# Expert rows sent from one copy, sixteen places for weights, and tiled expert products in groups of four

## The chip, the cores and the metric

The kernel runs on one core of one Trainium2 chip. The metric is the device time of one execution in microseconds. The kernel before takes 302.99 us, the median of three runs (302.73 to 303.29).

## What is computed

The reference takes x, two batches of 512 tokens with 256 channels, all in float32. It is a recurrent block followed by a mixture of experts, each added to x after a layer norm:

```python
x = x + _layernorm(attn(_layernorm(x)))     # gated complex running product over the 512 tokens
x = x + _layernorm(ffn(_layernorm(x)))
# ffn, for 1024 tokens, E=64 experts, hidden size I=176, K=6 chosen experts:
probs = softmax(x @ gate_w.T); topk_w, topk_idx = top_k(probs, 6)   # topk_w normalised
h = silu(x @ w1[e].T); y = h @ w2[e].T      # only the six chosen experts have weight
routed = sum over the six of topk_w * y
shared = (silu(g) * u) @ shared_down.T      # g, u = halves of x @ shared_gate_up.T
```

## The kernel before

The program has one instruction stream for each engine. All order between them is by semaphores written by hand. There are three stages.

**Start, the first block and the routing.** Tokens lie in eight chunks of 128. SyncE (SP) loads the inputs, writes empty rows to `x_slots` in HBM (64 experts, 128 rows each, a row is W = 264 floats: 256 of the token and a result row number in column 256), zeroes `y_rows` (L325), and loads the first eight pairs of expert weights. A pair is two experts' weights, 128 partitions by 1504 floats, in one DMA. TensorE does the products of the first block; the chunks go through normalising, turning (L685), the router's logits (L719), the choice of six experts (`choose`) and a place in each expert's list (`place`) in three units of 4, 2 and 2 chunks.

**Sends.** GpSimd (POOL) sends each chunk's rows to `x_slots`, one indirect DMA for each of the 48 (chunk, rank) pairs (L497), with at most two under way. The source is `xrow`, which holds six copies of each row, because each copy carries its own result row number; ScalarE makes five of them (`copy_rows`, L586) and GpSimd writes the numbers (`positions`, L435). Before the first send GpSimd waits for all empty rows and all zeroes of `y_rows`. Ranks are sent from the last to the first, and SP may load expert s's rows (L333) for s under 6 as soon as the ranks that can hold it have landed.

**Expert loop.** 66 steps s: 64 experts and two extra blocks for experts with over 128 tokens. Each step turns the rows with two transposes (`turn_rows`, L874), DVE copies them from PSUM (L1270), TensorE does `hidden` (L856 and L859), ScalarE the silu (L650, L651), TensorE does `output` (L866, L867), DVE copies the result (L1279) and GpSimd scatters it to `y_rows` (L521). The hidden size 176 is 128 and 48. The 48-row rests of the two experts of a pair share one block of 112 columns, so L859 and L867 compute both experts' rests each time although one is wanted. Weight pairs have 16 places, eight of them in the room of `xrow`, which is free only after the sends; pair q is loaded in the loop, one every second step.

**End.** SP loads the six results of each token from `y_rows`, TensorE and DVE sum them with the router's weights, then comes the last layer norm.

Of the kernel before, what the change touches and what calls it, by code (L numbers as in the profile page):

```python
# [21 lines left out]
def moe_block(nc, x, w_act, w_rec, w_val, gate, pairs, w12, w2b, sgu, sd_a, sd_b, out):  # L22
# [16 lines left out]
    NB = E + EXTRA  # L39
    X0 = E - 8  # L40
    W = C + 8
    YTRASH = TOPK * NTOK
    assert NT == 8 and KC == 2 and B == 2 and E % 2 == 0 and 0 < IR <= HALF and len(SC) == 3
# [5 lines left out]
    with ExitStack() as ctx:  # L49
# [3 lines left out]
        def sem(name):  # L53
# [33 lines left out]
        rows0 = sb("rows0", [P, TB * TOPK * W])  # L87
        rows1 = sb("rows1", [P, TB * TOPK * W])
        xrow = [r[:].rearrange("p (j k w) -> p j k w", j=TB, k=TOPK) for r in (rows0, rows1)]
        LOW = TOPK // 2  # L90
        ya = [r[:, NT * C * n:NT * C * (n + 1)].rearrange("p (c d) -> p c d", c=NT)
              for r in (rows1, rows0) for n in range(LOW)]
        yb = rows1[:, 0:2 * NT * C].rearrange("p (k c d) -> p k c d", k=2, c=NT)

        def scan_part(n, k):
            return rows1[:, B * T * n:B * T * (n + 1)].rearrange("p (k t) -> p k t", k=k)
# [37 lines left out]
        ext_a = sb("ext_a", [P, EXTRA, E])  # L134
        ext_b = sb("ext_b", [P, EXTRA, E])
        ext_m = sb("ext_m", [P, EXTRA, E])
# [7 lines left out]
        w_sb = sb("w_sb", [P, RING, PW])  # L144
        w_at = [w_sb[:, j, :] for j in range(RING)] + [r[:, PW * j:PW * j + PW] for r in (rows0, rows1) for j in range(4)]
        token_i = sb("token_i", [P, 16], I32)
        xT = sb("xT", [P, 2, KC, P])
        hT = sb("hT", [P, 2, P])
        hT_r = sb("hT_r", [P, 2, P])
        sq = work2[:].rearrange("p (b h) d -> p b (h d)", b=B).rearrange("p b (m t) -> p m b t", m=2)  # L150
        gsil = work2[:, 0:4, :].rearrange("p (a c) d -> p a (c d)", a=2)
        ow12, ow2b = w_sb[:, 1, 0:KC * I + C], w_sb[0:IR, 1, KC * I + C:KC * I + 2 * C]

        lg_b, rank_b, count_b = bank[4], bank[5], bank[7]
        x_b, h_b, y_b = (bank[5], bank[7]), bank[0:2], bank[2:4]
# [52 lines left out]
        copies_done = sem("copies_done")  # L208
        init_done = sem("init_done")
        sent_first = [[sem(f"sent_first{u}_{p}") for p in range(2)] for u in range(2)]  # L210
# [52 lines left out]
        def home(q):  # L263

            return q if q < 2 * RING else q % RING

        def loaded(q):

            return 16 * (1 + (q >= 2 * RING) + (q >= 3 * RING))
# [27 lines left out]
        def in_row(c):  # L297

            return xrow[c // TB][:, c % TB, 0, 0:C]
# [5 lines left out]
        def _(sp):  # L305
# [18 lines left out]
            for k in range(TOPK):  # L324
                sp.dma_start(yr[:, k], zeros[:].unsqueeze(1).to_broadcast([P, NT, C])).then_inc(init_done, 16)  # L325

            def load_pair(q):

                sp.dma_start(w_at[home(q)], pairs[q]).then_inc(w_ld[home(q)], 16)
# [5 lines left out]
            for q in range(RING):  # L335
                load_pair(q)
# [27 lines left out]
            for s in range(E - 8):  # L364
                if s == 12:
                    load_extra()
                sp.wait_ge(token_done, s + 1)
                load_rows(s + 8)
                if s % 2 and s < 6 * RING:
                    q = s // 2 + RING  # L370
                    if q >= 3 * RING:
                        sp.wait_ge(y_ps, 2 * (q - RING) + 2)
                    elif q >= 2 * RING:
                        sp.wait_ge(y_ps, 2 * (q - 2 * RING) + 2)
                    load_pair(q)
# [11 lines left out]
            with sp.If(sp.value_load(ext_i[0:1, 2 * EXTRA:2 * EXTRA + 1], min_val=0, max_val=1)):  # L387
                sp.wait_ge(y_ps, NB)
# [13 lines left out]
        def _(pool):  # L402
# [17 lines left out]
            pool.iota(empty_rows[:, :, C:C + 1].bitcast(I32), [[P, 8], [0, 1]], base=YTRASH, channel_multiplier=1  # L420
# [3 lines left out]
            pool.memset(hT_r[:], 0.0).then_inc(consts, 1)  # L424
# [8 lines left out]
            def positions(b):  # L433

                pool.memset(xrow[b][:, :, :, C + 1:], 0.0).then_inc(pos_done, 1)  # L435
                pool.iota(xrow[b][:, :, :, C:C + 1].bitcast(I32), [[1, TB], [NTOK, TOPK], [0, 1]], base=TB * b,
                          channel_multiplier=NT).then_inc(pos_done, 1)

            positions(0)
# [62 lines left out]
            pool.wait_ge(pos_done, 2)  # L502
            send(0)
            pool.wait_ge(pos_done, 4)
            send(1)
            send(2)
            for s in range(NB):
                if s == 4:
                    pool.wait_ge(ext_done, 1)
                    pool.wait_ge(y_mul, 4)  # L510
                    pool.memset(xz, 0.0).then_inc(pos_done, 1)
                    pool.wait_ge(pos_done, 5)
                    pool.iota(xz[:, :, C:C + 1].bitcast(I32), [[P, EXTRA], [0, 1]], base=YTRASH + 8 * P, channel_multiplier=1
# [436 lines left out]
        def _(dve):  # L950
# [314 lines left out]
            def take_rows(s):  # L1265

                dve.wait_ge(tx_ps, s + 1)
                if s >= 2:
                    dve.wait_ge(h_ps, s - 1)
# [125 lines left out]
```

## Time and profile before

| | |
|---|---|
| profiled execution, its time | 303.92 us |
| its span | 302.2 us |
| median of the runs | 302.99 us |
| mean granted TensorE clock | 0.908 |
| PE busy | 259.0 us (86%) |
| DVE busy | 175.8 us (58%) |
| POOL busy | 130.1 us (43%) |
| ACT busy | 106.9 us (35%) |
| bytes moved | 76.07 MB |

The profiled execution's span is 1.7 us under its own time, and its own time 0.9 us over the median. Busy time is not a bound by itself: matmuls are pipelined, and each stage has its own limit. A float32 matmul appears as two records (two passes), a transpose as one. "issue" in the chain of waits is time in which an engine waited for nothing that the profile shows.

### The profile page before, as it was taken

Reading aid. Unit: us, or ns where it says so; the run is one execution under the profiler, and the core shown is the slowest. Engines: PE = TensorE matmul, PEld = TensorE weight load, DVE = VectorE, ACT = ScalarE, POOL = GpSimd, SP = SyncE. Lnnn points to the kernel's source line nnn. Section 1 sums busy time; section 2 is a strip of 40 time slices with the busy share of each in tenths; the row PEclk is TensorE's granted clock in tenths of the full one; section 3 lists DMA queues with packets and bytes.
Section 4 is the critical chain, followed back from the end, with each engine's and each line's share of the span. In section 5 each row is a group of like instructions: output and inputs, shape, how many; then the busy total and the mean of one; then the engine's idle time right before and its main releaser. Section 6 shows DMA issues by size and latency. Waiting matters only on the chain.

```text
span 302.2 us, 4502 instructions
## 1 busy us (share of the span) xinstructions
PE 259.0 (86%) x1361; PEld 204.8 (68%) x1361; DVE 175.8 (58%) x599; ACT 106.9 (35%) x255; POOL 130.1 (43%) x166
## 2 busy tenths in 40 slices
PE   6759969494894599949999999999999999999990
PEld 6424758361353455838899999999999999963780
DVE  4439895899977648112677776344443344448184
ACT  2483661289012911251222222224444442220032
POOL 6008400003767576766674445554445554440000
PEclk9996997859596579986999999999999999999997
DMA  7999999993222222344899999996999942289613
GB/s 240 342 341 341 339 377 386 415 421 133 91 102 95 92 89 73 109 142 144 267 407 412 370 403 408 385 329 223 312 302 334 316 140 72 68 311 381 217 35 105
DMA packets 40858, 76.07 MB, mean 252 GB/s; under 512 B 4673, under 2 KB 30849, under 8 KB 40321
## 3 DMA queue, kind: packets, MB, share of 16 engines
q1 hardware_dynamic: 35264, 60.35, 57.8%
q0 software_dynamic: 5568, 15.42, 13.6%
q8 instruction: 12, 0.20, 0.3%
q14 instruction: 14, 0.11, 0.1%
HBM read 44.08 MB, written 31.67 MB: 251 GB/s over the span
## 4 chain that ended last, share of the span: by engine, by line
issue 25%; POOL 24%; DMA 21%; PE 17%; DVE 8%; ACT 3%; POOLq 0%; ACTq 0%; DVEq 0%
POOL y_rows L521 20%; DMA x_slots<-rows,slot_i 16%; PE bank L693 6%; POOL x_slots L497 3%; DMA rows<-y_rows 3%; PE bank L701 3%; DVE stats L968 2%; PE bank L710 2%; PE bank L906 2%; PE bank L933 1%; DMA y_rows<-zbuf,token_i 1%; PE bank L719 1%; PE bank L741 1%; DVE work L1321 1%; DMA x_sb<-x 1%
## 5 line engine op out<-in xcount | busy, mean ns | idle before, releaser
L521 POOL DMA_INDIRECT y_rows<-zbuf,token_i x66 | 63.9, 968 | 61.9 <-DVE zbuf L1279 60.7
L497 POOL DMA_INDIRECT x_slots<-rows,slot_i x48 | 47.8, 995 | 56.6 <-issue 39.9
L1279 DVE COPY zbuf<-bank 128x256 f32<-128x256 f32 x66 | 28.0, 425 | 65.0 <-PE bank L867 56.8
L650 ACT ACTIVATE hT<-bank 128x128 f32<-128x128 f32 x66 | 18.3, 278 | 91.7 <-PE bank L859 91.7
L1270 DVE COPY xT<-bank 128x256 f32<-128x256 f32 x66 | 27.4, 416 | 13.4 <-PE bank L874 13.3
L741 PE MATMUL bank<-x2nT,sgu_sb 128*128 128x512 f32 (+1 forms) x48 | 28.3, 744 | 5.7 <-DVE nt L1221 5.7
L856 PE MATMUL bank<-xT,w_sb 128*128 128x128 f32 x192 | 30.0, 280 | 0.0
L859 PE MATMUL bank<-xT,w_sb 128*112 128x128 f32 x192 | 29.7, 279 | 0.0
L866 PE MATMUL bank<-w_sb,hT 128*128 128x256 f32 x96 | 29.2, 386 | 0.0
L874 PE MATMUL bank<-ident,early 128*128 128x128 f32 x128 | 25.1, 277 | 4.7 <-DMA early<-x_slots 4.6
L867 PE MATMUL bank<-w_sb,hT_r 112*128 112x256 f32 x96 | 29.1, 385 | 0.0
L874 PEld LDWEIGHTS bank<-ident,early 128*128 128x128 f32 x128 | 17.9, 143 | 12.5 <-DMA early<-x_slots 4.5
L856 PEld LDWEIGHTS bank<-xT,w_sb 128*128 128x128 f32 x192 | 26.0, 196 | 0.1
L859 PEld LDWEIGHTS bank<-xT,w_sb 128*112 128x112 f32 x192 | 25.2, 183 | 0.0
L741 PEld LDWEIGHTS bank<-x2nT,sgu_sb 128*128 128x128 f32 (+1 forms) x48 | 10.7, 232 | 19.0 <-issue 12.3
L693 PE MATMUL bank<-early,attw 128*128 128x512 f32 x32 | 16.6, 678 | 6.0 <-ACT early L607 4.5
L867 PEld LDWEIGHTS bank<-w_sb,hT_r 112*128 112x128 f32 x96 | 18.6, 194 | 2.6
L530 ACT ACTIVATE rs<-ve 128x2 f32<-128x2 f32 (+1 forms) x12 | 2.4, 203 | 50.5 <-DVE ve L977 50.3
L651 ACT ACTIVATE hT_r<-bank 48x128 f32<-48x128 f32 x66 | 17.5, 265 | 0.8
L693 PEld LDWEIGHTS bank<-early,attw 128*128 128x128 f32 x32 | 6.8, 220 | 14.6 <-issue 14.6
L866 PEld LDWEIGHTS bank<-w_sb,hT 128*128 128x128 f32 x96 | 14.7, 194 | 0.2 <-ACT hT_r L651 0.2
L701 PE MATMUL bank<-attw,early 128*128 128x256 f32 x64 | 14.1, 379 | 0.0
(204 smaller groups left out, 451.1 us busy)
## 6 DMA issues: line engine op xcount, KB each, us to landing
w_sb<-pairs SPq DMA_DIRECT2D x24, 752.0 KB, 8.0
x_slots<-hidT SPq DMA_DIRECT2D x8, 1056.0 KB, 12.8
early<-x_slots SPq DMA_DIRECT2D x64, 132.0 KB, 5.9
y_rows<-zeros SPq DMA_DIRECT2D x6, 1024.0 KB, 10.9
rows<-pairs SPq DMA_DIRECT2D x8, 752.0 KB, 9.1
rows<-y_rows SPq DMA_DIRECT2D x4, 1024.0 KB, 7.0
rows<-y_rows SPq DMA_DIRECT2D x4, 512.0 KB, 6.0
y_rows<-zbuf,token_i POOLq DMA_INDIRECT x66, 5.6
```

Source lines behind the costliest of these rows:

```text
L497: pool.indirect_dma_start(x_slots, bass.IndirectOffsetOnAxis(ap=slot_i[:, c, k:k + 1], axis=0), xrow[c // TB][:, c % TB, k, :], None).then ...
L521: pool.indirect_dma_start(y_rows, bass.IndirectOffsetOnAxis(ap=token_i[:, s % 16:s % 16 + 1].bitcast(U32), axis=0), yS[:, s % 8, :], None) ...
L693: mm = pe.matmul(bank[4 + 2 * b + m][:], wact_sb[:, k, m, :], xnT[:, k % KC, b, late:late + T], start=(k == 0), stop=(k == 2 * KC - 1))
L701: mm = pe.matmul(bank[c // 2][:, C * (c % 2):C * (c % 2) + C], xnT[:, k % KC, b, at:at + P], wrec_sb[:, k, :], start=(k == 0), stop=(k == ...
L741: mm = pe.matmul(bank[2 * (n % 2) + g][0:rows, :], sgu_sb[:, k, IS * g + at:IS * g + at + rows], x2nT[:, k, T * half:T * half + T], start= ...
L856: pe.matmul(h_b[u][:, 0:P], w[:, PK * k + P * u:PK * k + P * u + P], xT[:, u, k, :], start=(k == 0), stop=(k == KC - 1))
L859: mm = pe.matmul(h_b[u][0:HALF + IR, P:2 * P], w[:, PK * k + 2 * P:PK * k + PK], xT[:, u, k, :], start=(k == 0), stop=(k == KC - 1))
L866: pe.matmul(y_b[u][:, 0:C], hT[:, u, :], w[:, PW2 + C * u:PW2 + C * u + C], start=True, stop=False)
L867: pe.matmul(y_b[u][:, 0:C], hT_r[0:HALF + IR, u, :], w[0:HALF + IR, PW2 + 2 * C:PW], start=False, stop=True).then_inc(y_ps, 1)
L874: mm = pe.transpose(x_b[s % 2][:, P * k:P * k + P], src[:, P * k:P * k + P], ident[:])
L1270: dve.tensor_copy(xT[:, s % 2].rearrange("p k t -> p (k t)"), x_b[s % 2][:, 0:C]).then_inc(xT_done, 1)
L1279: dve.tensor_copy(yS[:, s % 8, :], y_b[s % 2][:, 0:C]).then_inc(y_done, 1)
```

## The change

- A row of `x_slots` is W = C + E = 320 floats. Columns 256 to 319 hold a result row number for each of the 64 experts, so all six sends of a chunk read the same copy, `rows[:, c, :]`. DVE makes the numbers in `choose`, by a running sum over the mask and one more operation. `copy_rows` and `positions` are gone, and with them the waits of `send` on them.
- GpSimd no longer waits for the zeroes of `y_rows` before the sends, but after them.
- The weights have 16 places of their own. Twelve pairs are loaded ahead (0 to 7, 12 to 15); four of the places hold the scan's scratch until the first block is done. The loop loads 20 pairs instead of 24, three for every eight experts.
- The loop goes by pairs t (33 of them). The first products of the two experts run on the full array. The rests go into 64 columns of the array each (outputs on PSUM partitions 0 to 63 and 64 to 111), and the products of the 48 hidden rows use array rows 0 to 47 and 64 to 111, each for its own expert. Pairs 2 to 25 go in groups of two pairs (four experts): turns of the next two pairs, mains, rests, and outputs of the two pairs before. The other pairs go one by one.
- `xT`, `hT`, `hT_r` have four places, `y_b` four banks, ScalarE and DVE take whole pairs.
- Matmuls whose result nobody reads: five of 512 columns before the first `turn_unit`, two before the second and two before the third.
- In the second half's scan, `choose(0)` comes before the second half of the scaling, and `place(0)` before all levels.

```diff
-    W = C + 8
+    W = C + E
...
-            for q in range(RING):
+            for q in (*range(RING), *range(RING + LATE, 2 * RING)):
                 load_pair(q)
...
-                pool.wait_ge(copies_done, UNIT[u][-1] + 1)
-                    if u == 0 and n == 20:
-                        pool.wait_ge(kv_done, 2)
-                        positions(1)
...
-                        ap=slot_i[:, c, k:k + 1], axis=0), xrow[c // TB][:, c % TB, k, :], None
+                        ap=slot_i[:, c, k:k + 1], axis=0), rows[:, c, :], None
...
-            pool.wait_ge(init_done, 16 * (E // 8 + TOPK + 1))
+            pool.wait_ge(init_done, 16 * (E // 8 + 1))
...
+            def keep_warm(b, n):
+                for _ in range(n):
+                    pe.matmul(b[:], ident[:], attw[:, 0:2 * C], start=True, stop=True)
...
+            def main(t):
+                for i in range(2):
+                    for k in range(KC):
+                        pe.matmul(h_b[t % 2][:, P * i:P * i + P], w[:, PK * k + P * i:PK * k + P * i + P],
+                                  xT[:, t % 4, i, k, :], start=(k == 0), stop=(k == KC - 1))
+            def rest(t):
+                for k in range(KC):
+                    for i in range(2):
+                        r, n = HALF * i, (HALF, IR)[i]
+                        at = PK * k + 2 * P + r
+                        mm = pe.matmul(h_b[t % 2][r:r + n, 2 * P:3 * P], w[:, at:at + n],
+                                       xT[:, t % 4, i, k, :], start=(k == 0), stop=(k == KC - 1))
+            def output(*ts):
+                for t in ts:
+                    for i in range(2):
+                        r = HALF * i
+                        pe.matmul(y_b[2 * (t % 2) + i][:, 0:C], hT_r[r:r + IR, t % 4, :],
+                                  weights(2 * t)[r:r + IR, PW2 + 2 * C:PW], start=True, stop=False)
+                for t in ts:
+                    for i in range(2):
+                        mm = pe.matmul(y_b[2 * (t % 2) + i][:, 0:C], hT[:, t % 4, P * i:P * i + P],
+                                       weights(2 * t)[:, PW2 + C * i:PW2 + C * i + C], start=False, stop=True)
...
+            for a in range(*QUADS, 2):
+                turn_rows(a + 2)
+                turn_rows(a + 3)
+                main(a)
+                main(a + 1)
+                rest(a)
+                rest(a + 1)
+                if a > QUADS[0]:
+                    output(a - 2, a - 1)
...
+                link(dve.tensor_tensor_scan(prob[:, at, :].rearrange("p c e -> p (c e)"),
+                                            mask[:, at, :].rearrange("p c e -> p (c e)"), zeros[:, 0:E * len(cs)],
+                                            0.0, ALU.add, ALU.add))
+                mark(dve.scalar_tensor_tensor(rows[:, at, C:W].bitcast(I32), prob[:, at, :], -float(NTOK),
+                                              turn_no[:, at].unsqueeze(2).to_broadcast([P, len(cs), E]), ALU.mult, ALU.add))
```

## Rows read from the trace of the kernel before

**Rows 1.** Chain of waits, by time: start us, us, what

```profile
20.84 1.23 DVE rows L1010
...
69.71 0.43 DVE key L1109
...
70.81 0.19 DVE slot_i L1115
...
72.01 1.18 POOL x_slots L497
...
140.17 0.97 POOL x_slots L497
...
264.19 4.15 DMA y_rows<-zbuf,token_i
```

**Rows 2.** Busy time by stretch: us, PE, PEld, DVE, ACT, POOL, granted clock, DMA share, GB/s

```profile
54.00:59.20 5.20, 0.71 (x4) 0.31 (x3) 4.65 (x18) 1.30 (x3) 0.00 (x0) 0.97 1.05 418
...
61.90:65.50 3.60, 3.60 (x17) 3.60 (x18) 3.17 (x6) 3.60 (x4) 0.00 (x0) 0.50 1.02 423
...
69.00:72.00 3.00, 2.27 (x10) 0.91 (x7) 2.83 (x13) 2.88 (x5) 0.00 (x0) 0.97 0.25 104
...
150.00:176.00 26.00, 26.00 (x186) 23.95 (x185) 18.86 (x54) 6.47 (x27) 14.93 (x16) 1.00 1.04 395
```

**Rows 3.** TensorE's timeline in the expert loop: start us, us, engine, line

```profile
202.16 0.38 PE L874 MATMUL bank<-ident,early 128*128 128x128 f32 x2
202.38 0.61 PE L856 MATMUL bank<-xT,w_sb 128*128 128x128 f32 x4
202.83 0.60 PE L859 MATMUL bank<-xT,w_sb 128*112 128x128 f32 x4
203.26 0.60 PE L866 MATMUL bank<-w_sb,hT 128*128 128x256 f32 x2
203.70 0.60 PE L867 MATMUL bank<-w_sb,hT_r 112*128 112x256 f32 x2
204.13 0.27 PE L874 MATMUL bank<-ident,early 128*128 128x128 f32 x1
```

**Rows 4.** TensorE's timeline around the routing, and behind the loop

```profile
59.21 1.94 PE L685 MATMUL bank<-ident,rows 128*128 128x128 f32 x8 [4.50 <-ACT rows L537]
61.88 3.65 PE L719 MATMUL bank<-gate_sb,x2nT 128*128 128x64 f32 x16 [0.73 <-DVE x2nT L1081]
65.32 3.73 PE L741 MATMUL bank<-x2nT,sgu_sb 128*128 128x512 f32 x4
...
267.50 0.60 PE L867 MATMUL bank<-w_sb,hT_r 112*128 112x256 f32 x2
...
267.93 8.75 PE L911 MATMUL bank<-x2nT,ident 128*128 128x512 f32 x20
```

**Rows 5.** GpSimd's timeline of the sends, one of them

```profile
107.05 0.97 POOL L497 DMA_INDIRECT x_slots<-rows,slot_i  x1 [0.30 <-issue]
```

**Rows 6.** DMA issues of 60 to 80, 145 to 176 and 138 to 144 us, last number: us to landing

```profile
x_slots<-rows,slot_i POOLq DMA_INDIRECT x6, 2.5
...
y_rows<-zbuf,token_i POOLq DMA_INDIRECT x16, 6.1
...
y_rows<-zbuf,token_i POOLq DMA_INDIRECT x2, 3.5
```

**Rows 7.** Groups of instructions, 160 to 260 us: count, busy us, mean ns, idle before

```profile
L856 PE MATMUL bank<-xT,w_sb 128*128 128x128 f32 x132 | 20.1, 275 | 0.0
...
L856 PEld LDWEIGHTS bank<-xT,w_sb 128*128 128x128 f32 x132 | 17.3, 191 | 0.0
...
L1134 DVE TENSOR_TENSOR r<-r 128x512 f32<-128x512 f32 x5 | 3.5, 692 | 0.0
```

**Rows 8.** SyncE's queue: start us, us, what

```profile
145.53 0.90 SPq L333 DMA_DIRECT2D early<-x_slots  x2
```

**Rows 9.** DVE's timeline, the end of the first choice

```profile
67.64 0.30 DVE L1101 TENSOR_SCALAR mask<-left 128x256 bf16<-128x256 f32 x1
```

More of the change, by code:

```diff
@@ L297, in in_row @@
         def in_row(c):
-            return xrow[c // TB][:, c % TB, 0, 0:C]
+            return rows[:, c, 0:C]
         block = ctx.enter_context(nc.Block())
@@ L848, in weights @@
             def weights(s):
-                return wx if is_extra(s) else w_at[home(expert(s) // 2)]
-            def hidden(s):
-                u, w = s % 2, weights(s)
-                for k in range(KC):
-                    pe.matmul(h_b[u][:, 0:P], w[:, PK * k + P * u:PK * k + P * u + P], xT[:, u, k, :],
-                              start=(k == 0), stop=(k == KC - 1))
-                for k in range(KC):
-                    mm = pe.matmul(h_b[u][0:HALF + IR, P:2 * P], w[:, PK * k + 2 * P:PK * k + PK], xT[:, u, k, :],
-                                   start=(k == 0), stop=(k == KC - 1))
-                mm.then_inc(h_ps, 1)
@@ L863, in output @@
-            def output(s):
-                u, w = s % 2, weights(s)
-                pe.matmul(y_b[u][:, 0:C], hT[:, u, :], w[:, PW2 + C * u:PW2 + C * u + C], start=True, stop=False)
-                pe.matmul(y_b[u][:, 0:C], hT_r[0:HALF + IR, u, :], w[0:HALF + IR, PW2 + 2 * C:PW], start=False, stop=True
-                          ).then_inc(y_ps, 1)
-            def turn_rows(s):
-                src = xz[:, s - X0, :] if is_extra(s) else xg[:, expert(s) % 8, :]
-                for k in range(KC):
-                    mm = pe.transpose(x_b[s % 2][:, P * k:P * k + P], src[:, P * k:P * k + P], ident[:])
+                return wx if is_extra(s) else w_all[:, home(expert(s) // 2), :]
@@ new lines, in turn_rows @@
+            def turn_rows(t):
+                if t >= 2:
+                    pe.wait_ge(xT_done, t - 1)
+                for i in range(2):
+                    s = 2 * t + i
+                    if is_extra(s):
+                        pe.wait_ge(xz_in[s - X0], 16)
+                    else:
+                        pe.wait_ge(xg_in[expert(s) % 8], 16 * (expert(s) // 8 + 1))
+                    src = xz[:, s - X0, :] if is_extra(s) else xg[:, expert(s) % 8, :]
+                    for k in range(KC):
+                        at = C * i + P * k
+                        mm = pe.transpose(x_b[t % 2][:, at:at + P], src[:, P * k:P * k + P], ident[:])
@@ new lines, in take_output @@
+            def take_output(t):
+                dve.wait_ge(y_ps, t + 1)
+                for s in (2 * t, 2 * t + 1):
+                    if s >= 8:
+                        dve.wait_ge(scat[s % 8], scattered(s - 8))
+                    dve.tensor_copy(yS[:, s % 8, :], y_b[s % 4][:, 0:C]).then_inc(y_done, 1)
+            take_rows(0)
+            take_rows(1)
+            take_output(0)
+            take_rows(2)
+            take_rows(3)
+            take_output(1)
+            for a in range(*QUADS, 2):
+                take_rows(a + 2)
+                take_rows(a + 3)
+                for n in range(2 * a - 8, min(2 * a - 4, 4 + 3 * TOPK)):
+                    if n >= 0:
+                        weigh(n)
+                if a > QUADS[0]:
+                    take_output(a - 2)
+                    take_output(a - 1)
@@ L1290, in _ @@
+            for t in range(QUADS[1], NP):
+                if t > QUADS[1] and t + 1 < NP:
+                    take_rows(t + 1)
+                if t == QUADS[1]:
+                    take_output(t - 2)
+                take_output(t - 1)
+            take_output(NP - 1)
             with dve.If(dve.value_load(ext_i[0:1, 2 * EXTRA:2 * EXTRA + 1], min_val=0, max_val=1)):
```

281 lines of the change are left out of this document (140 added, 141 removed).

## The prediction

> **What bounds the kernel now.** I read the chain of waits first. It goes over GpSimd for most of its length: sends from 72.01 to 140.17 us, then scatters up to 264.19, then the results' loads and the sum [rows 1]. That the chain names GpSimd in the loop is misleading. An indirect DMA holds it for 0.97 us and the next can follow 0.30 later, 1.27 us for each [rows 5]. TensorE's timeline shows the true pace: its step goes from 202.16 to 204.13, 1.97 us, without a gap [rows 3], and it is busy for all of 150 to 176 us at full clock, the 2.4 GHz level [rows 2]. In the sends the bound is the landing: two under way, each 2.5 us after issue [rows 6]; two sends take 2.7 us with the time to react, 1.36 each; 47 steps of it are 64 of the 68.2 us, and some stalls the rest. So there are three parts: up to the first send, the sends (last one, E, at 140.17), and from E to the end of the loop's last product at 268.1 [rows 4], 127.9 us. The end of the kernel, 34 us, is not changed.
>
> **The loop's work.** Differences of starts [rows 3] give the pitch of a record: 0.22 us for two transposes (0.11 each), 0.44 for four records of 128 columns (0.11), 0.43 for two of 256 (0.22). A pair before: 4 transposes 0.44, 8 main 0.88, 8 rest 0.88, 4 + 4 output 0.88 + 0.88, in all 3.95. After, the eight rest records and the four of the 48 rows can overlap in twos, if two tiles of the array work at once. No row of before shows tiles, so I bound it. Never two at once: 3.95 as now. Always two at once: rest 0.44, rows 0.44, a pair 3.08. I take a value between. A float32 matmul is two records that need the same tile, and the order is tile a, a, b, b. If records start in program order, only the second of one and the first of the next overlap: 8 records need 5 places instead of 8, 16 in a group 9, the row products 4 records 3 places, 8 in a group 5. The Trainium skill (TensorE: Matmul & The Clock Gate, What overlaps and what doesn't) says that matmuls start and end strictly in program order while different tiles run together; by it the sum would be the one in places, and no row here shows tiles.
>
> A group of two pairs is then 0.88 turns + 1.76 main + 9 x 0.11 rest + 5 x 0.22 rows + 1.76 output = 6.49 us, against 7.90 before. A pair alone (t = 26 to 32) is 0.44 + 0.88 + 0.55 + 0.66 + 0.88 = 3.41 against 3.95. Weight loads should not bind: at a granted clock of 0.50 a record with 128 weight columns and 64 moving columns had a pitch of 0.228 us [rows 4, 2], so 0.114 at full clock; the rests load 64 or 48 columns and should need half of it.
>
> **Changing tiles.** Each group changes three times: full array to column tiles, to row tiles, to full. The timeline has changes of shape (transposes, 128 columns, 112 columns, 112 rows), and all of them keep the pitch [rows 3]; by these nearest rows a change costs 0, the value I take. The other end: the engine empties itself first. A record lasts 275 ns [rows 7] at a pitch of 110, so 0.165 us per change is exposed; 12 groups and 7 single pairs make 57 changes, 9.4 us. With a weight load of 0.19 us [rows 7] not hidden either, it is some 0.35 each, 20 us. Concerning this the Trainium skill (TensorEngine Tiling, Key Properties) speaks against the change: changing the tiling mode drains the engine. By it the sum would carry the 9.4 us and not the 0; the trace of before has no change of mode to check it on.
>
> **Start of the loop.** The first quad needs rows of experts 8 to 11 turned before its mains. The load of expert 5 goes out when the last send has landed, E + 2.5; then SP issues 6 to 11 and two pairs of weights, eight DMAs at 0.45 to 0.5 us [rows 8], to E + 6.5; landing some 3, between the 2.5 and 6.1 of [rows 6], turning 0.44: the first quad's main starts at about E + 10. Then 12 groups less the turns already counted, 12 x 6.49 - 0.88 = 77.0; singles 7 x 1.43 main and rest, 5 turns 2.2, outputs 2.86 + 7 x 1.54, in all 25.9; 0.7 for the last silu. E to the end of the last product: 113.6 us against 127.9, so **-14.3**.
>
> **What else could bind in the loop.** GpSimd: four scatters 5.1 us per 6.49. DVE per group: four weighing operations on 512 columns of 0.69 [rows 7], two copies of 512 columns at the same, four of 256 at some 0.43 (as another operation of that size, [rows 1]) and two small ones, some 6.1 us, just hidden. DMA: a group of four pairs moves 8 row blocks of 0.164 MB, 8 scatters of 0.131 and 3 weight pairs of 0.77, 4.67 MB in 13.0 us, 360 GB/s, where before 395 were moved [rows 2]. All three are hidden by little. Depth is enough: a row load has two groups, 13 us, to land.
>
> **Up to the first send.** The first turns, logits and gate products run at clock 0.50, the 1.2 GHz level, after 4.50 us of idle [rows 2, 4]; the stretch before them was granted 0.97. Five dummies, each 2 records of 0.43 us [rows 4], fill 4.3 of these 4.5 us. At the full level turns 1.94, logits 3.65 and the gate product 3.5 us halve. DVE then is the path: choice 2.4 us from the logits (65.53 to 67.94 before [rows 4, 9]), now from 62.8, plus the running sum over 256 elements (512 took 1.23 [rows 1], so 0.65), plus one operation 0.45, plus half of the scaling 0.65, plus place 1.3 (69.71 to 71.0 [rows 1]): slots ready at about 68.3 against 71.0 [rows 1]. **-2.7**. Bounds: 0, if the clock is not kept, then +0.3 for the DVE work; -3.5. The removed copies and zero-waits are worth nothing of their own here: the first send came 1 us after the slots. The scan ends some 1.1 us later; unit 2's slots come at about 103, before the 25th send needs them.
>
> **The sends.** Two changes make them slower. First, four more weight pairs (3.08 MB) and wider empty rows (1.84 + 0.06 MB) are queued before: 4.97 MB at 418 GB/s [rows 2] are 11.9 us. Before, this traffic ended at about 70.5, just ahead of the sends: 104 GB/s in 69 to 72 [rows 2]. After, it ends at about 82.5, and the sends from 69.3 run beside it for 13.2 us. There landing is not 2.5 us. Bounds: no effect, or 6.1 as scatters had beside full queues, with 3.5 beside light ones [rows 6]. I take 4.8, between the last two: two sends take 5.1 us, 5.2 sends instead of 9.7, so 4.5 x 1.36 = **+6.2** (0 to +7.7). Second, a row is 1280 bytes instead of 1056: 29 kB more per send at 400 GB/s, 0.07 us on 24 landings, **+1.7**. GpSimd's own pieces for `positions` lay in waits for landings, 0 to -1; I take 0. E moves by -2.7 + 6.2 + 1.7 = **+5.2**.
>
> **The sum.** +5.2 - 14.3 = -9.1, and +0.9 at the end, since a pair's two scatters are now ready together and go 1.27 apart: -8.2. The profiled execution's own time is 303.92 (span 302.2), so 295.7; it stood 0.9 above the median, so 294.8. I say 295.
>
> **Rivals.**
> 1. *Slower: changing tiles empties TensorE.* Place: three changes in each of 19 rounds. For it: 275 ns a record against a pitch of 110 [rows 7]. Against it: the pitch is held over every change of shape. At 0.165 us the time is 304, at 0.35 it is 315. It decides from 8.2 / 57 = 0.14 us per change. Chance 0.22. The skill's rule named above is this rival.
> 2. *The tiles don't overlap* (the change doesn't do what it says): a group 7.90, a single 3.95, +12 x 1.41 + 7 x 0.55 = 20.8, so 316. For it: float32 is never shown tiled here. Chance 0.07.
> 3. *Full overlap and free sends:* 8 of 16 places and 4 of 8 save 12 x 0.33 + 7 x 0.33 = 6.3 more, and sends undisturbed 6.2: 283. Chance 0.17.
> 4. *A hidden engine comes out:* DMA at 360 of 395 GB/s, or DVE at 6.1 of 6.49. Groups of 6.9 add 5 us: 300. Chance 0.12.
> The forecast has 0.42, its own range 290 to 299.
>
> **Range and chances.** 0.2% is about what a measurement of this kernel can tell from no change. Faster: the forecast, rival 3, most of 4: 0.66. Same 0.04, slower 0.30. The range reaches down to rival 3 and up to rival 1 with an empty engine and a bit more: 283 to 308, leaving out its upper half and rival 2.
>
> **What would show it.** In the profile after: a group of four experts should take about 6.5 us on TensorE without idle; rests and row products should start in twos; a gap of 0.1 us or more at each change of tile would be rival 1. The clock in 59 to 69 should be full and the slots ready near 68. The sends of the first 13 us should be 2.5 us apart and the last send near 145. I would be wrong if DMA or DVE releases TensorE in the loop, or if E stays at 140.

## The result and the profile after

The changed kernel takes 313.59 us (median of 10 runs), the kernel before 303.43 beside it: a ratio of 1.0311, 95% interval 1.0264 to 1.0358. Some executions of a kernel are disturbed and over 1.5% longer than its fastest; the ratios and the medians of the experiments leave them out (two of the ten here, whose median is 312.8 without them; three of e7, two of e11, one each of e4, e5, e6, e8 and e14). I had forecast 295, faster. The profiled execution has a span of 310.5 us against 302.2, 8.3 more. The three parts of the prediction moved so:

| | before | after | forecast |
|---|---|---|---|
| last send (E) | 140.2 | 143.9 (+3.7) | +5.2 |
| E to the loop's last product | 127.9 | 126.8 (-1.1) | -14.3 |
| last product to the end | 34.1 | 39.9 (+5.8) | +0.9 |

**The sends.** GpSimd's timeline of the changed kernel (start us, us, what, idle before and what ended it), which answers to [rows 1] and [rows 5]:

```profile
69.51 1.32 POOL L493 DMA_INDIRECT x_slots<-rows,slot_i  x1 [33.14 <-DVE slot_i L1154]
71.13 0.96 POOL L493 DMA_INDIRECT x_slots<-rows,slot_i  x1 [0.30 <-issue]
76.15 1.02 POOL L493 DMA_INDIRECT x_slots<-rows,slot_i  x1 [4.06 <-DMA x_slots<-rows,slot_i]
77.61 0.96 POOL L493 DMA_INDIRECT x_slots<-rows,slot_i  x1 [0.44 <-DMA x_slots<-rows,slot_i]
82.42 1.28 POOL L493 DMA_INDIRECT x_slots<-rows,slot_i  x1 [3.85 <-DMA x_slots<-rows,slot_i]
...
143.85 0.96 POOL L493 DMA_INDIRECT x_slots<-rows,slot_i  x1 [0.72 <-DMA x_slots<-rows,slot_i]
```

The first send is 2.5 us sooner (69.51 against 72.01), as forecast; the granted clock is 1.00 from 58 to 67 us, where it was 0.50 at 61.9 to 65.5 before [rows 2]. Then two sends take 6.5 us until the queues empty at 83 us. One trace gives the last send only roughly: in the ten kernels of this document whose sends are the same as here it starts at 143.9 to 147.2 us, the middle at 145.5, which is +5.3, and the first send at 67.7 to 69.6. Busy time of 71 to 84 us and of 84 to 105 us shows the border: DMA share 1.01, then 0.34 (columns as in [rows 2]).

```profile
71.00:84.00 13.00, 5.47 (x8) 2.23 (x8) 12.21 (x49) 0.00 (x0) 4.21 (x4) 0.61 1.01 409
84.00:105.00 21.00, 17.73 (x64) 10.97 (x63) 16.20 (x67) 5.85 (x13) 14.37 (x15) 0.84 0.34 122
```

**The group.** TensorE's timeline of the changed kernel in the loop, which answers to [rows 3]:

```profile
189.81 1.04 PE L900 MATMUL bank<-ident,early 128*128 128x128 f32 x8
190.68 1.95 PE L857 MATMUL bank<-work,w_all 128*128 128x128 f32 x16
192.56 1.09 PE L867 MATMUL bank<-work,w_all 128*64 128x128 f32 x16
193.58 1.13 PE L879 MATMUL bank<-w_all,sda_sb 48*128 48x256 f32 x8
194.64 1.99 PE L883 MATMUL bank<-w_all,sgu_sb 128*128 128x256 f32 x8
196.47 1.04 PE L900 MATMUL bank<-ident,early 128*128 128x128 f32 x8
```

A group of four experts takes 6.67 us (189.81 to 196.47; 6.49 forecast, 7.90 before), and from 190.68 us on all groups do. The tiles do what they are for.

**The way into the groups.** TensorE's timeline at its beginning:

```profile
155.94 1.95 PE L857 MATMUL bank<-work,w_all 128*128 128x128 f32 x16
157.82 1.09 PE L867 MATMUL bank<-work,w_all 128*64 128x128 f32 x16
158.86 0.42 PE L900 MATMUL bank<-ident,early 128*128 128x128 f32 x2
159.75 0.44 PE L900 MATMUL bank<-ident,early 128*128 128x128 f32 x2 [0.47 <-DMA early<-x_slots]
163.06 0.78 PE L900 MATMUL bank<-ident,early 128*128 128x128 f32 x4 [2.86 <-DMA early<-x_slots]
163.67 2.77 PE L857 MATMUL bank<-work,w_all 128*128 128x128 f32 x16
166.36 1.88 PE L867 MATMUL bank<-work,w_all 128*64 128x128 f32 x16
...
171.94 1.95 PE L857 MATMUL bank<-work,w_all 128*128 128x128 f32 x16
173.82 1.09 PE L867 MATMUL bank<-work,w_all 128*64 128x128 f32 x16
```

The first group's mains start at 155.94, E + 12.1. The next start at 163.67, 171.94, 183.04 and 190.68. Without waits they would come 3.8 us (the first group has no result products) and then 6.67 us apart; so the loss ahead of each (I call it a hole) is 3.9, 1.6, 4.4 and 1.0 us, 10.9 together. The landing of rows (`early<-x_slots`) ends the waits of the first and the third. In the second and the fourth TensorE waits for nothing: it is slow. Behind 2.86 and 3.16 us of idle the granted clock is 0.67 in the mean of 163.1 to 168.2 us and 0.60 in that of 182.0 to 185.9, so it stands at its lower level, 1.2 GHz, for part of both. There 16 main and 16 rest records take 2.69 and 1.81 us (163.67, 166.36, 168.17) instead of 1.88 and 1.02: that is the 1.6. With the slower turns of the first and third hole, some 3.3 of the 10.9 us are the clock, which comes with the waits, and 7.6 the waits. SP's timeline says why the third is there (columns as for GpSimd above; SPq is SP issuing a transfer):

```profile
157.43 0.87 SPq L338 DMA_DIRECT2D early<-x_slots  x2
158.36 0.43 SPq L334 DMA_DIRECT2D w_all<-pairs  x1
167.09 1.49 SPq L357 DMA_DIRECT2D r<-x_slots  x2
...
174.13 0.91 SPq L338 DMA_DIRECT2D early<-x_slots  x2
...
```

And SP's waits of the changed kernel from 100 us on, the row for the extra block's scatter (total us, times, longest):

```profile
SPq L356 <- DMA x_slots<-r,ext_r: 6.9, 1, 6.9
```

From 158.8 to 174.1 us SP issues no load of rows. In step 12 it stands in `load_extra`, first for the scatter of the extra rows, then for ten loads of its own. The order is old. But GpSimd reaches that scatter only behind the first four result scatters, and these are late now: results come in pairs, and the first at 150.9 us.

**The end.** The chain of waits of the changed kernel, which answers to the last row of [rows 1]:

```profile
269.69 7.99 DMA y_rows<-zbuf,token_i
277.69 5.94 DMA w_all<-y_rows
...
283.77 6.23 PE bank L966 x10
```

The same pieces before, behind the scatter at 264.19 [rows 1]:

```profile
268.35 8.69 DMA rows<-y_rows
277.17 4.53 PE bank L933 x10
```

The scatter that the chain runs through is that of expert 60's result (step 62 of 0 to 65). It starts 5.5 us later than before and lands after 8.0 us instead of 4.15; the load that waits for it takes 5.9 us instead of 8.7. The last line is ten products that nobody reads, which both kernels have ahead of the sum. They take 6.23 us instead of 4.53: TensorE had been idle for 4.54 us (0.49 before), and the granted clock is 0.72 (1.00 before). So the 5.8 us more are 3.0 (this scatter started 3.9 us ahead of TensorE's last product and now 0.95), 1.1 for landing and load together (13.9 for 12.8), and 1.7 of clock.

### The profile page after: what moved, and what is told of

Its sections match the earlier page's. It is cut to its first block, busy times and chain, and to the rows that moved or that the text cites. A ratio compares the mean times of both kernels' runs of the same rounds, so it can differ in the third digit from the quotient of the medians.

```text
span 310.5 us, 4198 instructions
## 1 busy us (share of the span) xinstructions
PE 252.8 (81%) x1379; PEld 182.6 (59%) x1379; DVE 175.5 (57%) x542; ACT 81.0 (26%) x181; POOL 129.4 (42%) x163
## 4 chain that ended last, share of the span: by engine, by line
PE 42%; DMA 30%; DVE 12%; issue 7%; POOL 4%; SPq 2%; ACT 2%; ACTq 0%; POOLq 0%; DVEq 0%
DMA x_slots<-rows,slot_i 19%; PE bank L883 8%; PE bank L857 8%; PE bank L676 5%; PE bank L879 5%; PE bank L867 4%; PE bank L900 3%; DMA early<-x_slots 3%; PE bank L684 3%; DMA y_rows<-zbuf,token_i 3%; DVE stats L1001 2%; DMA x_slots<-r,ext_r 2%; PE bank L966 2%; DMA w_all<-y_rows 2%; PE bank L693 2%
## 5 line engine op out<-in xcount | busy, mean ns | idle before, releaser
L632 ACT ACTIVATE sgu_sb<-bank 128x256 f32<-128x256 f32 x33 | 12.7, 384 | 110.3 <-PE bank L867 110.3
L1309 DVE COPY work<-bank 128x512 f32<-128x512 f32 x33 | 22.4, 684 | 30.3 <-PE bank L900 30.3
L857 PE MATMUL bank<-work,w_all 128*128 128x128 f32 x256 | 35.6, 295 | 1.8 <-DVE work L1309 1.8
L857 PEld LDWEIGHTS bank<-work,w_all 128*128 128x128 f32 x256 | 33.7, 210 | 2.6 <-issue 2.5
L883 PE MATMUL bank<-w_all,sgu_sb 128*128 128x256 f32 x128 | 33.9, 404 | 0.0
L883 PEld LDWEIGHTS bank<-w_all,sgu_sb 128*128 128x128 f32 x128 | 23.2, 193 | 9.3 <-issue 6.9
L867 PE MATMUL bank<-work,w_all 128*64 128x128 f32 (+1 forms) x256 | 20.0, 297 | 0.0
L879 PE MATMUL bank<-w_all,sda_sb 48*128 48x256 f32 x128 | 19.8, 417 | 0.0
L867 PEld LDWEIGHTS bank<-work,w_all 128*64 128x64 f32 (+1 forms) x256 | 14.8, 139 | 2.7 <-issue 0.7
L879 PEld LDWEIGHTS bank<-w_all,sda_sb 48*128 48x128 f32 x128 | 10.9, 189 | 4.3 <-issue 3.6
L684 PEld LDWEIGHTS bank<-attw,early 128*128 128x128 f32 x64 | 12.2, 190 | 2.1 <-issue 0.5
```

The costliest lines, as they stand in the source:

```text
L684: mm = pe.matmul(bank[c // 2][:, C * (c % 2):C * (c % 2) + C], xnT[:, k % KC, b, at:at + P], wrec_sb[:, k, :], start=(k == 0), stop=(k == ...
L857: pe.matmul(h_b[t % 2][:, P * i:P * i + P], w[:, PK * k + P * i:PK * k + P * i + P], xT[:, t % 4, i, k, :], start=(k == 0), stop=(k == KC ...
L867: mm = pe.matmul(h_b[t % 2][r:r + n, 2 * P:3 * P], w[:, at:at + n], xT[:, t % 4, i, k, :], start=(k == 0), stop=(k == KC - 1))
L879: pe.matmul(y_b[2 * (t % 2) + i][:, 0:C], hT_r[r:r + IR, t % 4, :], weights(2 * t)[r:r + IR, PW2 + 2 * C:PW], start=True, stop=False)
L883: mm = pe.matmul(y_b[2 * (t % 2) + i][:, 0:C], hT[:, t % 4, P * i:P * i + P], weights(2 * t)[:, PW2 + C * i:PW2 + C * i + C], start=False, ...
L1309: dve.tensor_copy(xT[:, t % 4].rearrange("p i k t -> p (i k t)"), x_b[t % 2][:]).then_inc(xT_done, 1)
```

## The experiments

Ratios are to the kernel before on the same chip; where two kernels ran on different chips, their ratios are the safer comparison. e2, e3 and e4 are built on e1, e6 and e9 on e5, e7 and e8 on e6, e11 on e9, e12 on e11, e15 on e14, e10 on the kernel before and the others on the changed kernel. e3 and e15 compute other results: in e3 a result also carries the other expert's rest, in e15 the second expert's rest is made with the first one's weights. Medians in us.

| run | median | ratio to before, interval |
|---|---|---|
| e1 extra block at step 24 | 310.69 | 1.026 (1.021 to 1.031) |
| e2 rests by expert | 312.16 | 1.032 (1.025 to 1.039) |
| e3 untiled | 323.74 | 1.073 (1.067 to 1.079) |
| e4 eight pairs ahead | 308.95 | 1.018 (1.010 to 1.025) |
| e5 extra block at step 48 | 308.55 | 1.017 (1.012 to 1.022) |
| e6 single start | 312.91 | 1.034 (1.030 to 1.039) |
| e7 early outputs | 309.47 | 1.019 (1.013 to 1.025) |
| e8 no dummies | 315.63 | 1.038 (1.033 to 1.043) |
| e9 four sends under way | 296.97 | 0.984 (0.978 to 0.990) |
| e10 before, four sends | 296.16 | 0.979 (0.974 to 0.984) |
| e11 four sends, early outputs | 294.5 | 0.977 (0.972 to 0.982) |
| e12 and weights later | 287.64 | 0.948 (0.944 to 0.953) |
| e13 only weights later | 314.60 | 1.040 (1.035 to 1.045) |
| e14 weights later, extra at 48 | 302.7 | 0.998 (0.995 to 1.002) |
| e15 same tile | 314.68 | 1.045 (1.038 to 1.052) |

### Do the tiles work?

```diff
 # e3
-    mm = pe.matmul(h_b[t % 2][r:r + n, 2 * P:3 * P], w[:, at:at + n],
+    mm = pe.matmul(h_b[t % 2][0:HALF + IR, 2 * P + P * i:3 * P + P * i], w[:, PK * k + 2 * P:PK * k + PK],
...
-    hT_r[r:r + IR, t % 4, :], weights(2 * t)[r:r + IR, PW2 + 2 * C:PW]
+    hT_r[0:HALF + IR, t % 4, :], weights(2 * t)[0:HALF + IR, PW2 + 2 * C:PW]
 # and the order of e2
 # e2 (in rest)
-    for k in range(KC):
-        for i in range(2):
+    for i in range(2):
+        for k in range(KC):
 # e15: as e2, with
-            r, n = HALF * i, (HALF, IR)[i]
-            at = PK * k + 2 * P + r
+            r, n = 0, HALF
+            at = PK * k + 2 * P
```

> The extra block late, and no tiles: each expert's rest product takes the 112 columns of both experts and each row product all 112 rows, as in the kernel before, with the groups and all else as in the changed kernel. The result rows then also carry the other expert's rest, the instruction counts are the same. Theory A, tiles overlap and changing them is cheap: without them a group takes 7.9 us instead of 6.67, a single pair 3.95 instead of 3.61, so 12 x 1.24 + 7 x 0.35 = 17 us slower than the run with only the extra block late. Theory B, the loop is bound by DMA: under 5 us slower.

> The extra block late as in the run before it, and the rest products of a pair ordered by expert first (tiles a,a,a,a,b,b,b,b instead of a,a,b,b,a,a,b,b). Theory A, records start in program order and only neighbours in different tiles overlap: 7 places instead of 5 in a pair, 13 instead of 9 in a group, so a group of two pairs takes 0.44 us more (6.67 to 7.11), a single pair 0.22, in all about 12 x 0.44 + 7 x 0.22 = 6.8 us slower than the run before it. Theory B, the engine reorders or overlaps tiles freely: the group stays at 6.67 us. Rival C, the DMA engines set the pace of the loop: the rest products take longer but the time does not move.

> As e14 (weights later, extra block at step 48), and the rest products of both experts of a pair go into the same 64 columns of the array, so the second expert's rest is computed on the first one's place and with the first one's weights; the count of records is the same. Theory A, the gain comes from two tiles working side by side: now 16 records of 0.11 us follow each other, rests take 1.76 us instead of 1.04 in a group, a group some 7.4 us instead of 6.67, and the time is some 10 us above e14. Theory B, a record on 64 columns is half as long by itself: a group stays near 6.7 us and the time does not move.

TensorE's timeline of e3, one group of four:

```profile
189.68 1.95 PE L857 MATMUL bank<-work,w_all 128*128 128x128 f32 x16
191.47 1.91 PE L867 MATMUL bank<-work,w_all 128*112 128x128 f32 x16
193.22 1.89 PE L879 MATMUL bank<-w_all,sda_sb 112*128 112x256 f32 x8
194.95 1.89 PE L883 MATMUL bank<-w_all,sgu_sb 128*128 128x256 f32 x8
196.68 1.04 PE L900 MATMUL bank<-ident,early 128*128 128x128 f32 x8
```

The rest phase of e2, in TensorE's timeline:

```profile
190.99 1.13 PE L867 MATMUL bank<-work,w_all 128*64 128x128 f32 x16
192.05 1.13 PE L879 MATMUL bank<-w_all,sda_sb 48*128 48x256 f32 x8
```

And that of e15:

```profile
191.84 1.96 PE L867 MATMUL bank<-work,w_all 128*64 128x128 f32 x16
193.73 1.13 PE L879 MATMUL bank<-w_all,sda_sb 48*128 48x256 f32 x8
```

Without tiles a group takes 7.87 us and the time is 13 us over e1's (17 expected; the slower groups wait less for their rows, of e1's holes of 3.5, 1.6 and 1.7 us only one of 2.4 is left). With both rests in one tile the rest phase takes 1.89 us (191.84 to 193.73) instead of 1.02, and the time is 12 us over e14's (14 by the ratios): two tiles do work side by side, and a record on half the columns is not faster by itself. The order of the records costs almost nothing: by expert, the rest phase takes 1.06 us instead of 1.02 and a group 6.71 instead of 6.67, where I expected 7.11. My places (only neighbours overlap) are refuted. The Trainium skill (TensorE: Matmul & The Clock Gate, What overlaps and what doesn't) has matmuls start strictly in program order; the 1.06 us for 16 records of 0.11 us in that order don't agree with my reading of that, and the timeline does not separate the records of two tiles well enough to say how they pair.

Full overlap would leave a group 7.87 - 0.88 - 0.87 = 6.12 us. Measured are 6.67: if the overlap is full, the three changes of tile cost 0.55, some 0.18 us each. Three rows speak for that reading. The main and result phases, whose records have no partner, are 0.09 and 0.10 us longer than in e3. The rest phase of e15, where nothing can overlap, is 0.14 us over e3's 1.75; the one in two tiles is 0.14 over half of 1.75, so nothing is left that less than full overlap would have to explain. For the row products (1.06 us for half of 1.73) no such run was made. The Trainium skill (TensorEngine Tiling, Key Properties) says that a change of mode drains the engine; the trace agrees in that each phase beside a change is longer, and the 0.18 us are near the 0.165 us that rival 1 took from [rows 7]. I had set 0. Two errors, too little overlap and too cheap changes, gave 6.49 for 6.67; that the sum came out near is luck.

### Who holds the rows back?

```diff
 # e1: step 24; e5: step 48
-                if s == 12:
+                if s == 48:
                     load_extra()
 # e13, e14: weight loads from step 9 on, one at every second step
-                n = s // 2 - s // 8
-                if s % 2 and s % 8 != 7 and n < len(in_loop):
+                n = s // 2 - 4
+                if s % 2 and 0 <= n < len(in_loop):
```

> The changed kernel with SyncE's block for the two extra blocks of rows (wait for their scatter, two row loads, eight weight loads) moved from step 12 to step 24 of its loop. Theory A, SyncE stands still from 158.8 to 174.1 us behind that wait and the row loads of experts 20 and on are late: the holes of 3.9, 1.6, 4.4 and 1.0 us before the groups at 163.7, 171.9, 183.0 and 190.7 us go, all groups come 6.67 us apart, and the time falls by 8 to 11 us, to about 302 to 304. Theory B, the DMA engines are full there (busy share 0.97 to 1.02) and the rows would be late anyhow: under 3 us, and the holes stay or move.

> The changed kernel with SyncE's block for the extra rows at step 48, where few row loads are left. With it at step 24 the holes before groups 183.0 and 190.7 us went and one of 1.7 us came at 203.5 behind the eight weight loads. Theory A: that one goes too, all groups but the first three come 6.67 us apart, last send to the main of pair 24 takes 88 us (93.5 in the changed kernel), and the time is 4 to 5 us under the changed kernel's. Theory B, the DMA engines hold the rows back all along the loop: holes remain and nothing is won over step 24.

> The changed kernel with one edit: the loop's weight loads begin at step 9, one at every second step. Theory A, the five weight pairs asked for in steps 1 to 11 crowd the row loads: without them the holes ahead of the groups at 163.7 and 171.9 us shrink (7.7 and 8.3 us to near 3.9 and 6.7), and the scatter of the extra rows lands sooner, so SyncE stands still for less; the time falls by 5 to 8 us, to 305 to 308. Rival, SyncE's stop at step 12 sets the holes whatever the queues hold: under 2 us.

> The same and the extra block at step 48; two sends under way as in the changed kernel. Theory A: the loop runs as in e12, last send to the main of pair 24 some 83 to 85 us (93.5 in the changed kernel), so 8 to 10 us under the changed kernel, near 303: even with the kernel before, since the later last send is left. Rival: the gain of e12 came from the four sends together with it, and here it is under 5 us.

e1 wins 2 us of the 8 to 11 expected, which is within the intervals: the holes of 4.4 and 1.0 us go, one of 1.7 comes at 203.5 behind the eight weight loads, and the first two stay. In e5 only the first two stay as well (3.9 us, and 1.6 us of low clock behind it); last send to the main of pair 24 is 88.1 us, as expected, and the time is some 4 us under the changed kernel's. e13 wins nothing (5 to 8 us expected): the first groups come 3.8 and 6.8 us apart, without a hole, but then one of 12 us follows. TensorE's timeline of e13:

```profile
178.73 0.66 PE L900 MATMUL bank<-ident,early 128*128 128x128 f32 x2 [7.13 <-DMA early<-x_slots]
180.99 0.69 PE L900 MATMUL bank<-ident,early 128*128 128x128 f32 x2 [1.60 <-DMA early<-x_slots]
183.51 1.09 PE L900 MATMUL bank<-ident,early 128*128 128x128 f32 x4 [1.83 <-DMA early<-x_slots]
...
```

And the same wait of SP in e13:

```profile
SPq L356 <- DMA x_slots<-r,ext_r: 6.7, 1, 6.7
```

Both together (e14) win some 10 us: 302.7, level with the kernel before. Last send to the main of pair 24 is 82.0 us, against 93.5 in the changed kernel, 88.1 with the first edit alone (e5) and 93.6 with the second alone (e13); one hole of 1.6 us is left. So there are two causes, and each hides the other. SP's stop at step 12 delays the rows of experts 20 and on; the weight pairs asked for from step 1 on crowd the rows of experts 8 to 19. The DMA issues of the changed kernel from 146 to 164 us (KB each, median us from issue to landing) have the rows landing in 6.4 us:

```profile
early<-x_slots SPq DMA_DIRECT2D x15, 160.0 KB, 6.4
```

With the weights later they take 3.9 (the same view of e12, below, from 136 to 150 us):

```profile
early<-x_slots SPq DMA_DIRECT2D x15, 160.0 KB, 3.9
```

e14 differs from e5 by that edit alone: there they take 3.8 us (148 to 166) for 6.6 (149 to 167).

> As e5, and the first six pairs (not two) go one by one, each result product ahead of the next turn; groups begin at pair 6. Theory A, the way into the groups is what the loop lost: the first group's mains wait for the rows of eight experts more than have been turned, 12 us behind the last send, while the kernel before was at its full pace 4.8 us behind it. With single pairs the loop is at pace from about 6 us behind the last send: last send to the main of pair 24 takes 83 to 85 us instead of 88, time 3 to 5 us under e5. Theory B, the full DMA queues behind the last send (weight pairs and rows together) set it: the holes only move to the single pairs, under 1 us.

```diff
 # e6, on e5
-        QUADS = (2, 26)
+        QUADS = (6, 26)
...
+            for t in range(QUADS[0]):
+                main(t)
+                rest(t)
+                if t:
+                    output(t - 1)
+                turn_rows(t + 1)
```

A miss: e6 is 4 us slower than e5. Its single pairs come 4.95 us apart, since in my order each main waits for the copy of the turn just ahead of it (1.1 us), where before two experts take 3.95. It does not tell the theories apart.

### The sends

```diff
 # e9, e10: four semaphores in turn instead of two
-                    if n >= 2 and u < 2:
-                        pool.wait_ge(sent_first[u][n % 2], 16 * (n // 2))
-                    if n >= 2 and u == 2:
-                        pool.wait_ge(sent[k + 1][n % 2], 16)
+                    if n >= 4 and u < 2:
+                        pool.wait_ge(sent_first[u][n % 4], 16 * (n // 4))
+                    if n >= 4 and u == 2:
+                        pool.wait_ge(sent[k + 2][n % 2], 16)
 # e4
-            for q in (*range(RING), *range(RING + LATE, 2 * RING)):
+            for q in range(RING):
 # e8: no keep_warm calls
```

> The extra block late, and only eight pairs of weights loaded ahead; the other 24 come in the loop, one every second expert as in the kernel before. Theory A, the four pairs more ahead (3.1 MB, 7.4 us of full queues) hold back the first sends: the sends then end some 3 us earlier (143.9 to 141), as the crowded stretch shrinks from 82 to about 75 us. Against it the loop has 3.1 MB more: if its DMA engines are the bound (8.5 us at 360 GB/s) the gain is lost and the time is up to 5 us longer; if TensorE is the bound the time is 3 us shorter.

> As e6, without the nine dummies ahead of the three turns of the routing. Theory A, they bring the first send from 72 to 69.5 us, but the queues are full until 83 us and two sends take 6.5 us there, so the 2.5 us are worth only one send less behind 83 us: the last send comes 0.5 to 1.5 us later without them. Rival B, the full 2.5 us come through: 2.5 us slower. Rival C, nothing.

> As e5 (extra block at step 48), and four row sends may be under way instead of two. Theory A, the sends are bound by landing (two per 6.5 us beside full queues up to 83 us, two per 2.74 us after), and that is where the change lost 4 to 7 us: with four under way GpSimd's own 1.27 us is the pace, 69.6 + 47 x 1.27 = 129.3 and some stalls, last send near 131 to 134 instead of 144 to 147, and the time falls by 10 to 14 us to 295 to 299. Theory B, landing grows with the number under way (the DMA engines or the writes to HBM are the limit): last send stays above 140, under 3 us.

> The kernel before with four sends under way and nothing else. Theory A: first send 72.0, 47 x 1.27 behind it 131.7, last send near 132 to 134 instead of 140.2, time 6 to 8 us shorter, 295 to 297. Since here the first sends meet no queue, the gain is smaller than in e9; the difference of the two gains is what the crowded queues cost the change. Theory B: no gain.

e4: 12 sends are out by 90 us instead of 8 or 9, the last one is at 143.2 (141 expected), and the time is 1.7 us under e1's. The intervals of the two overlap, so this is a hint only. In the loop the price is seen: holes of 2.5 and 1.4 us ahead of the mains at 199.7 and 207.7, the second of low clock (16 main records from 199.71 on take 3.25 us).

e8: without the dummies the first send is at 72.2, the last at 147.7; in e6, with them, 67.7 and 143.9. The gain seems to come through, as rival B has it, but this is not shown. The ten kernels with the same dummies and sends differ by 3.3 us in the last send (143.9 to 147.2), and the time is 2.7 us longer by the medians, 1.1 by the ratios, whose intervals overlap.

e9: the last send is at 134.9, and the time 11.6 us under e5's by the medians, 10.1 by the ratios (10 to 14 expected). e10: last send at 131.3, 6.6 us under the kernel before (6 to 8 expected). Both as theory A has it. With two under way, it was the landing and not GpSimd that set the pace, in both kernels. The difference of the gains, some 4 to 5 us, is what two under way cost the change beyond the kernel before; the crowded queues are the likely reason, no run isolates them.

### The end, and a better version

```diff
 # e7 (on e6), e11 (on e9): result products of the last pairs first
+                if t >= NP - 3:
+                    output(t - 1)
                 main(t)
                 rest(t)
```

> As e6, and for the last three pairs the result product of the pair before comes ahead of the main instead of behind the rest. Theory A, the end is set by the landing of expert 60's scatter, from which the six result loads (6.3 MB) run: it comes 1.5 us sooner and the time falls by 1 to 1.5 us though TensorE ends no sooner. Theory B, the end follows TensorE's last product: no change, or 0.5 us longer for more changes of tile and the uncovered silu.

> As e9, and the last three result products ahead of the mains, as in e7. Theory A, the end hangs on the landing of expert 60's scatter: 1.5 us or more under e9, though TensorE's last product comes later. Theory B: no difference.

> As e11, and the loop's weight loads begin at step 9 instead of step 1, then one at every second step. Theory A, behind the last send the row loads of experts 8 to 15 share the queues with five weight pairs (landing 6.4 to 7.6 us instead of 2.3), and the first groups wait for them: the first group's mains start 2 to 4 us sooner behind the last send, the holes behind it shrink, 2 to 4 us under e11. Against it, the loop then moves 1.36 MB per pair of experts, 408 GB/s at 3.33 us, more than the 360 to 395 seen: if that binds, holes come later and the gain is lost.

e7 is 3.4 us under e6, and e11 2.4 us under e9 (there the intervals overlap), though TensorE's last product comes later: the unread products behind it start at 271.96 instead of 269.98 in e7. I expected expert 60's scatter 1.5 us sooner. GpSimd's timeline of e6 has it at 269.19:

```profile
269.19 0.96 POOL L515 DMA_INDIRECT y_rows<-zbuf,token_i  x1 [0.94 <-DVE zbuf L1324]
```

e7's has it at 268.97, only 0.2 us sooner, in a run whose last group's mains start 0.2 us later:

```profile
268.97 0.96 POOL L515 DMA_INDIRECT y_rows<-zbuf,token_i  x1 [1.67 <-DVE zbuf L1326]
```

The load behind it lands 0.7 us sooner (282.96 for 283.62). The other 2.2 of the 2.9 us between the two spans are the ten unread products ahead of the sum: in e6 they take 6.78 us behind 5.03 us of idle, at a granted clock of 0.66, in e7 4.53 us behind 2.38 us of idle, at 1.00. In e9 and e11 it is 6.23 us behind 3.04 of idle, and 4.53 behind none. So the end does hang on expert 60's result, but most of what the edit wins is the clock: a later last product leaves TensorE idle for less time before the sum.

e12 has all four edits: 287.64 us, 5.2% faster than the kernel before and 6.9 us under e11, where 2 to 4 were expected. From the last send to the main of pair 24 it takes 84.7 us, 3.4 less than e11, as expected; another 2.0 us are an earlier last send (132.3 for 134.3), which the edit does not touch. Its groups begin 3.8 and 6.8 us apart, without a hole until one of 1.7 us at 210.0; TensorE's timeline of the first:

```profile
144.35 1.95 PE L857 MATMUL bank<-work,w_all 128*128 128x128 f32 x16
146.23 1.09 PE L867 MATMUL bank<-work,w_all 128*64 128x128 f32 x16
147.25 1.09 PE L900 MATMUL bank<-ident,early 128*128 128x128 f32 x8
148.17 1.95 PE L857 MATMUL bank<-work,w_all 128*128 128x128 f32 x16
```

## Why the prediction was wrong

- **Bound of the loop, and the sum of a group: right.** 6.67 us for 6.49, a single pair 3.60 for 3.41. The tiles are worth 1.2 us a group (e3). Its parts were both wrong, and e2 and e3 show how.
- **"Changing tiles" at 0: mis-sized.** 0.18 us each. With the better overlap the two cancel.
- **"Depth is enough: a row load has two groups, 13 us, to land": the step that failed.** It holds in the steady loop, where no hole is left. It does not hold behind the last send. There the first group has no result products and is 3.8 us long, the queues hold the weight pairs of steps 1 to 11, and SP issues no load of rows for 15.3 us (158.8 to 174.1) because of its stop in step 12. I had checked each engine's sum per group, and not SP's order: `load_extra` is not in the prediction at all, since its text is unchanged. What changed is when its wait is fulfilled. The runs show 10.9 us of holes in its place, 7.6 of waits and 3.3 of the low clock behind them, a cost that the prediction did not have either. e14 takes 9.3 of the 10.9 away, by the two edits that name these two causes.
- **"Start of the loop" at E + 10: 12.1.** 2.1 us short, by the same crowding: with the weight loads later it is 9.5 in e13 and 9.9 in e14.
- **A slip in the sum:** the result products of pairs 24 and 25 were counted among the twelve groups and again among the singles, 2.9 us too much. With 2.1 + 10.9 of the two points above, 12 x 0.18 = 2.1 for the groups and 0.9 for the single pairs, less 2.9, this makes 13.1 of the 13.2 us by which 126.8 exceeds 113.6.
- **"The end of the kernel, 34 us, is not changed": wrong.** It took 5.8 us more, 0.9 forecast. It hangs on expert 60's result, whose scatter started 3.9 us ahead of TensorE's last product when results came one by one and starts 0.95 ahead in pairs: 3.0 us, where I had only the 1.27 us between two scatters in mind. Landing and load take 1.1 us more, and the unread products ahead of the sum 1.7 us more, at a granted clock of 0.72 instead of 1.00. e7 and e11 bear the last part out.
- **The sends: right.** +3.7 us in the trace and +5.3 in the middle of ten, for +5.2. The first send came as forecast; two sends beside full queues took 6.5 us instead of 5.1, and yet five were out by 83 us, where the forecast had 5.2 of them. That the dummies' gain reaches the last send in full, as the sum had it, is likely and not shown (e8).
- **Rivals.** Rival 1 had the price of a change of tile right, 0.165 us, and was meant as the reason for a slower kernel; with the better overlap it cost 0.18 us a group against the forecast, not more. Rival 4, a hidden engine coming out, was the nearest to what happened, at 300 us; it was the landing of row loads at the start of the groups, and not the DMA's bandwidth in the steady loop.

Still open: how records of two tiles pair in time, and how much of the +1.7 us for wider rows is real. With quiet queues two sends take 2.74 us, 2.70 before, which would be at most 0.9 of the 1.7 us; no run isolates it. Open too: whether the row products overlap in full, and what the last send's spread of 3.3 us between like kernels comes from.

## What to carry to other kernels

When steps are grouped to make an engine cheaper per step, follow each queue through the new order by hand, unchanged lines too: a wait that was fulfilled long before can become the last one. Check prefetch depth where the pipeline is entered, with the queues as full as they are there, not at its steady pace. And where few transfers are allowed under way, the landing time is a cost of the path: letting four go instead of two was worth 6.6 us in the kernel before and 10 to 12 in the changed one, nearly as much as the tiles (13 us, e3). And a wait costs TensorE more than its length where the granted clock falls behind it (3.3 us on top of 7.6 here), so count the slow records too.

## What the runs showed of the hardware

- Two column tiles and two row tiles work side by side on float32: 16 rest records take 1.02 us in two tiles and 1.89 in one. A change of tile costs some 0.18 us, an estimate that takes the overlap as full.
- An indirect DMA of 128 rows of 1280 bytes lands in 2.5 us with quiet queues (90 to 140 us) and in 6.3 with weight loads in them (69 to 80 us); with four under way GpSimd issues one every 1.30 (e10) to 1.38 us (e12), with two one every 1.45 in the kernel before.
- The granted clock can fall behind idle time. The ten unread products ahead of the sum take 4.53 us in the kernel before, e7, e10, e11 and e12, where TensorE had been idle for 0 to 2.4 us; 6.0 to 7.3 us in the twelve others, idle for 3.0 to 5.7 us (granted clock 1.00 before and in e7 and e12, 0.72 in the changed kernel, 0.60 in e1). In the loop it is less regular: behind 2.44 us of idle in e9 the clock was 0.50 (153.8 to 158.3 us), behind 3.20 us in e4 it was 1.00 (163.3 to 167.0).
